# ScalarE's order at the end of a round: B matrices and gates before the normalisation, C matrices behind the next input

**Profiler page.** The page is one execution under the profiler, slowest core; times in us unless marked ns, Lnnn a source line. Parts: engine busy times, 40 slices in busy tenths (PEclk is TensorE's granted clock), DMA queues, the critical chain, the costliest instruction groups (busy, mean ns, idle before and its releaser), DMA issues. The chain is left out here.

```text
span 724.1 us, 11626 instructions
## 1 busy us (share of the span) xinstructions
PE 586.1 (81%) x3097; PEld 400.7 (55%) x3098; DVE 494.4 (68%) x1235; ACT 348.0 (48%) x671; POOL 379.5 (52%) x465
## 2 busy tenths in 40 slices
PE   3058597879979997996998899799788999999910
PEld 1045474656647665674665666557455666666610
DVE  3747838777996896797699689675955344444447
ACT  3536564566456356655644745532511445554500
POOL 4615626631961673386087248336631366766744
PEclk9569679999999999999999999999989899999975
DMA  7200000000000000000000001300010122222156
GB/s 211 57 0 9 22 1 0 31 1 0 16 16 1 0 31 1 1 23 8 1 8 23 1 1 45 160 1 32 31 30 1 38 76 74 76 77 75 58 164 185
DMA packets 33646, 28.78 MB, mean 40 GB/s; under 512 B 7855, under 2 KB 30769, under 8 KB 33344
## 3 DMA queue, kind: packets, MB, share of 16 engines
q1 hardware_dynamic: 28992, 19.14, 9.2%
q0 software_dynamic: 4608, 9.07, 3.8%
HBM read 16.97 MB, written 11.75 MB: 40 GB/s over the span
## 5 line engine op out<-in xcount | busy, mean ns | idle before, releaser
L1702 POOL TENSOR_TENSOR seg<-adt,cst 128x512 f32<-128x512 f32 x64 | 73.8, 1158 | 94.1 <-PE bank L517 94.0
L459 PE MATMUL bank<-uT_hi,wc 128*128 128x512 f32 x256 | 88.4, 451 | 8.9 <-DVE w_in L959 5.7
L1809 POOL DMA_INDIRECT pairs<-zs,to_row x72 | 71.5, 994 | 28.4 <-issue 26.6
L1796 POOL DMA_INDIRECT slots<-xr,slot x64 | 65.5, 1023 | 17.4 <-issue 17.1
L751 PE MATMUL bank<-work,xnT 128*128 x144 | 73.7, 594 | 0.0
L1248 DVE TENSOR_TENSOR xqr<-magic,bank 128x256 f32<-128x256 f32 x72 | 30.3, 421 | 61.7 <-ACT magic L1598 60.7
L1492 ACT ACTIVATE bank<-bank 128x512 f32<-128x512 f32 x64 | 37.5, 586 | 72.0 <-PE bank L517 72.0
L517 PE MATMUL bank<-seg,cst 128*128 128x512 f32 x128 | 68.4, 617 | 0.0
L459 PEld LDWEIGHTS bank<-uT_hi,wc 128*128 128x128 f32 x256 | 49.4, 198 | 20.8 <-DVE w_in L959 6.3
L967 DVE TENSOR_TENSOR mm_<-bank,gm 128x512 f32<-128x512 f32 x64 | 43.9, 685 | 24.0 <-ACT bank L1492 24.0
L1598 ACT ACTIVATE magic<-bank 128x256 f32<-128x256 f32 x72 | 27.7, 384 | 56.6 <-PE bank L751 56.6
(11 more groups left out here) (237 smaller groups left out, 1503.9 us busy)
## 6 DMA issues: line engine op xcount, KB each, us to landing
xe<-slots SPq DMA_DIRECT2D x72, 66.0 KB, 1.8
x_all<-in_x SPq DMA_DIRECT2D x8, 256.0 KB, 5.5
work<-in_w SPq DMA_DIRECT2D x1, 2048.0 KB, 7.8
wc<-pairs SPq DMA_DIRECT2D x4, 512.0 KB, 5.5
out<-x_all SPq DMA_DIRECT2D x8, 256.0 KB, 2.6
pairs<-zs,to_row POOLq DMA_INDIRECT x72, 2.4
slots<-xr,slot POOLq DMA_INDIRECT x64, 2.3
work<-in_w SPq DMA_DIRECT2D x1, 1024.0 KB, 9.9
```

The costliest lines, as they stand in the source:

```text
L459: mm = nc.tensor.matmul(ps[:], one, u[:, first + k:first + k + S], start=(part == 0 and k == 0), stop=(part == 2 and k == len(w) - 1))
L1702: g.tensor_tensor(seg[:, u % 2, :, :], adt[n % 2][:, c, d * HEADS:(d + 1) * HEADS].unsqueeze(2).to_broadcast([P, HEADS, P]), cst[:, (UPTO, ...
L1796: g.indirect_dma_start(slots_d, bass.IndirectOffsetOnAxis(ap=slot[:, k, j:j + 1], axis=0), xr[:, j, :], None).then_inc(scattered, 16)
L1809: g.indirect_dma_start(pairs_d, bass.IndirectOffsetOnAxis(ap=to_row[:, n, :], axis=0), ye[:, n, :], None, bounds_check=B * S * TOP - 1, oo ...
```

**Starting point.**

| what | value |
|---|---|
| median of 3 runs | 730.89 us (729.0 to 733.84) |
| profiled execution | 726.15 us, span 724.1 us |
| granted TensorE clock, mean | 0.928 |
| busy PE / PEld | 586.1 us (81%) / 400.7 us (55%) |
| busy DVE | 494.4 us (68%) |
| busy ACT | 348.0 us (48%) |
| busy POOL | 379.5 us (52%) |

**Reference program.**

```python
xn = layernorm(x)                                   # layer 0
x = x + gated_recurrence(xn) + fp8_matmul(xn)       # a scan over 512 steps, three gates
u = layernorm(x)                                    # layer 1
z, xBC, dt = split(u @ in_proj_w.T)                 # z: 256 columns, xBC: 256 + 4*128, dt: 8
xBC = silu(causal_conv(xBC, taps=4) + conv_b)       # x, and B and C of two directions
# chunks of 128, forward and backward:
Y_diag = (C @ B.T * exp(segsum(A * dt))) @ (x * dt) # C @ B.T is the "Gram" product
Y_off  = (C @ carried_state) * exp(cumsum(A * dt))
y = shift(Y + x * D), both directions added, + x * (x @ fc_D_w.T + D)
x = x + rmsnorm(y * silu(z)) @ out_proj_w.T + top2_of_8_experts(u)
```

**Change tried.** Two orders change, and no instruction is added or left out. On TensorE the turning of the normalised rows, `l0_u`, moves ahead of the last unit's product within the chunk (`mx_within(n, 7)`) and the shift of unit 6. On ScalarE the normalisation `norm_apply(l, 1)` moves behind the Silu of B (`mx_biased`) and the evictions of z (`mx_conv` 6 and 7); the copies of the turned B (`mx_timemajor`) and of the turned input (`l0_uT`) move ahead of the Silu of C (`mx_tapped`), and with it ahead of the preload of the exponential table.

```diff
@@ TensorE, round_ @@
                 if conv:
                     mx_timemajor(c, 2)
                     mx_timemajor(c, 3)
+                if l0:
+                    l0_u(l)
                 if units:
                     mx_within(n, 7)
                     mx_shift(n, 6)
-                if l0:
-                    l0_u(l)
                 if conv:
                     mx_gram(c, 0)
                     mx_gram(c, 1)
@@ ScalarE, round_ @@
                 if units:
                     mx_decay(n, 7)
-                if l0:
-                    norm_apply(l, 1)
                 if conv:
                     mx_biased(c, 0)
                     mx_biased(c, 1)
                     mx_conv(c, 6)
                     mx_conv(c, 7)
+                if l0:
+                    norm_apply(l, 1)
+                if conv:
+                    mx_timemajor(c, 2)
+                    mx_timemajor(c, 3)
+                if l0:
+                    l0_uT(l)
+                if conv:
                     mx_tapped(c, 0)
                     mx_tapped(c, 1)
                     exponentials()
-
-                if conv:
-                    mx_timemajor(c, 2)
-                    mx_timemajor(c, 3)
-                if l0:
-                    l0_uT(l)
                 if conv:
                     mx_decay(c, 0)
```

More of the change, by code:

```diff
@@ L1563, in round_ @@
                     mx_conv(c, 7)
-                    mx_tapped(c, 0)
-                    mx_tapped(c, 1)
-                    exponentials()
+                if l0:
+                    norm_apply(l, 1)
                 if conv:
@@ L1572, in round_ @@
                     l0_uT(l)
+                if conv:
+                    mx_tapped(c, 0)
+                    mx_tapped(c, 1)
+                    exponentials()
                 if conv:
```

**Effect.**

| | before | after |
|---|---|---|
| median | 729.94 us (728.6 to 733.84, 4 runs) | 701.64 us (700.84 to 703.79, 4 runs) |
| profiled execution / span | 726.15 / 724.1 us | 700.84 / 698.8 us |
| granted TensorE clock, mean | 0.928 | 0.931 |
| busy PE / DVE / ACT / POOL | 586.1 / 494.4 / 348.0 / 379.5 us | 581.0 / 496.2 / 347.4 / 379.3 us |

In the two profiled executions, whose clocks are nearly equal, the spans differ by 25.3 us. Each engine is busy for about as long as before; what went is waiting.

A forecast was written before the change was run, and what follows sets the result against it. TensorE sets the pace and waits for badly ordered ScalarE at each round's end. About seven rounds gain 2.7 us, less in the first and last: 15 to 19 us; 17 off 730.9 gives 714 us, between 707 and 723.

The forecast's parts named there:

- The main cause: End of each round: ScalarE idles 2.80 us until GpSimd's offset; TensorE waits for the z eviction, 2.9 us a round.
- The second cause: Between C and the Gram matmuls: a 1.28 us table load and 1.08 us of B copies; the load falls behind.
- The gain per round: End of each round: C ends near 278.4, and the next convolution starts near 280.2, 2.7 us earlier.
- a wait on TensorE's turning of the rows: ScalarE's chain to the end of C: about 0.3 us added to 8.4 for TensorE turning rows between.
- The first round: First and last rounds: less gain than 2.7 us, as they lack the recurrence or the next input.
- the 2 us taken off: Whole kernel: allowance for smaller first and last gains and possible VectorE waits; 17 us taken from 15 to 19.
- The forecast's other way: TensorE: rows turned before the last chunk's product let late statistics hold it up; about 734 us, chance of slower 0.03.

**Why the prediction was right about the cause and wrong about the size.**

**The main cause, forecast and shown.** In each of rounds 1 to 6 ScalarE had waited 2.80 us for the offset that GpSimd computes for the normalisation, with the Silu of B, of the gates (z) and of C queued behind that wait, and TensorE in turn waited 2.90 us for the gates. The change fills this time with the table load, B and the gates. With the normalisation moved alone the kernel took 710.7 us of 730.99 beside it, about 20 us less; with everything but that move it took 732.79 us, no gain.

**The second cause, also forecast.** The 1.28 us table load and the copies of the turned B had stood between C and the Gram matmuls, which multiply C by B. Taking the load out of that chain gives the rest, from 710.7 to 701.64 us. As the change does it, with the copies ahead of C, it needs TensorE's half: with the rows turned late on TensorE, the input copies, now ahead of C, waited 1.01 us for them, and the kernel took 709.57 us. It can also be had without that half: leaving C ahead of the copies and moving only the load behind them gave equal rounds (58.05 us against 58.17).

**Where it failed: the size, 17 us forecast, 28 measured, outside the range of 707 to 723.** The forecast was seven rounds at 2.7 us, 18.9 us, of which it took 17, for less gain in the first and last and for possible waits on VectorE. Three terms were wrong.

1. *The gain per round was put at 2.7 us and measured 3.3.* This is the step that failed. The forecast summed ScalarE's durations from the end of the last exponential to the end of C to 8.4 us, and added 0.3 for a wait on TensorE's turning of the rows. Measured were 8.1 us, not 8.7: the load starts at 259.69 and C ends at 267.79. ScalarE's copies overlap by 0.11 to 0.14 us, so the two input copies of 0.61 and 0.62 took 0.96 from start to start, and the wait on TensorE did not occur, because TensorE turned the rows (264.93 to 265.53) while ScalarE still copied the turned B (264.69 to 265.77). Over seven rounds the 0.6 us are 4 us.
2. *The first round was forecast to gain less than the others; it gained 4.0 us, more than rounds 1 to 5.* It has no recurrence, and there ScalarE had waited 4.84 us for the offset, not 2.80. The table load, B and gates (81.20 to 84.61 us) now fit into that wait whole, with 1.41 us of it left, and the second table load left the chain too.
3. *No term stood for TensorE's clock, and the 2 us taken off, in part for waits on VectorE in the next round, were not lost.* TensorE's waits on VectorE between the Gram matmuls of rounds 1 and 5 were 11.8 us before and 11.9 after. As for the clock, thirteen executions of the kernel before took from 726.24 us, at a mean granted clock of 0.928, to 736.96, at 0.898; the four after took 700.84 to 703.79 us at 0.925 to 0.931. Between executions of nearly equal clock (0.928 before, 0.929 and 0.931 after) the difference is 22 to 25 us, not 28. So, as an estimate from these executions, about 3 to 6 us of the measured gain go with the baseline's lower clock. In the kernel before, the stretches behind two of TensorE's 2.90 us waits were granted 0.50 and 0.53, which is 1.2 GHz for all or nearly all of them; the changed kernel has no such wait there. But behind the other four such waits the grant was 1.00, and in the changed kernel it fell behind a wait of 1.30 us. Over all executions the two kernels in which the wait for the gates stands (23 executions, the kernel before and the one with everything but the normalisation's move) had mean clocks of 0.898 to 0.928, and the four with the normalisation moved (16 executions) 0.914 to 0.932. That the change itself keeps the clock up is likely by this, but it is not shown; no run isolated it.

The terms in the profiled executions: rounds 0 to 6 gained 24.8 us and the whole span 25.3, in which round 6 holds a slower stretch of the kernel before and round 7 one of the kernel after; the medians lie another 3 us apart.

**What was feared did not happen.** The forecast's other way was that the normalised rows, turned ahead of the last unit's product, would hold TensorE up. In the round read they began at 264.93 us, at once behind the turned B, and between 120 and 540 us TensorE waited for them once, 0.2 us.

One rule of the Trainium skill bears on the change: the page "ScalarE: Activation LUTs", section "Table sets: the hidden batching unit", says that cheap functions such as copy and identity are in every table set. By it the normalisation (an identity with scale and bias) and the copies may stand between two uses of Silu without a further load. The trace agrees: between Silu of B and Silu of C at 260.99 and 266.62 us no load appears, and the load count of a round is what it was.

**What to carry to other kernels.**

When an in-order engine idles on one input while work with its inputs ready stands behind it, look at who waits for that work: an engine that is busy half the time can still set the pace. Move the ready work ahead, and keep table loads behind the last result that another engine awaits. An order on one engine can need its counterpart on the other; run each half alone, because here one half was worth 20 us, the other nothing without it. Look for the smaller edit too: with the normalisation and one table load moved, and nothing else, the rounds at full clock were as short.

**What the runs showed of the hardware.**

The lower clock is not a property of the program alone. The same matmuls behind the same 1.30 us wait ran at 1.2 GHz for some 10 us with the table load moved behind the copies, for a few in the kernel after, and not at all in the kernel before (granted 1.00 from 474 to 486 us), and thirteen executions of one unchanged kernel spread over 726.24 to 736.96 us as their mean clock went from 0.928 to 0.898. A difference of 3 us in 700 is therefore to be read with the clock beside it. The Trainium skill, "TensorE: Matmul & The Clock Gate", Part 1, calls the count of slow matmuls at a kernel's start variable from run to run. The slow stretches told here lie in the middle of the kernels (402 to 405 and 456 to 460 us, for instance).

The table load cost ScalarE 1.30 us from its own start to the next instruction's (259.69 to 260.99 us), with the instruction before it ending 0.02 us ahead. "ScalarE: Activation LUTs" of the Trainium skill, section "What ACT_TABLE_LOAD costs", gives about 1.28 us for the load, which agrees, and 1.38 us for a drain beside it, which this trace does not show.
